# The output accumulated in memory, and the gathers of expert rows moved into the last expert, in a fused attention and mixture-of-experts block

**Profiler page.** The page is one execution under the profiler, slowest core; times in us unless marked ns, Lnnn a source line. Parts: engine busy times, 40 slices in busy tenths (PEclk is TensorE's granted clock), DMA queues, the critical chain, the costliest instruction groups (busy, mean ns, idle before and its releaser), DMA issues. The chain is left out here.

```text
span 1749.0 us, 28428 instructions
## 1 busy us (share of the span) xinstructions
PE 1560.7 (89%) x10412; PEld 962.2 (55%) x10413; DVE 915.9 (52%) x1089; ACT 827.4 (47%) x1547; POOL 515.7 (29%) x333
## 2 busy tenths in 40 slices
PE   6888999999999999999971499999999999999960
PEld 2665333333333333333351388888888888888850
DVE  4647869999999999999361011211211111121217
ACT  3531668888888888888850112112121211212212
POOL 0323011512111211111104650826625343441015
PEclk8988789999999999999985699999999999999985
DMA  6354454444444444430083511432404140401028
GB/s 224 121 113 102 67 147 78 73 97 97 98 97 97 97 98 98 97 67 3 2 336 120 218 47 34 170 135 69 171 33 168 34 170 30 174 30 54 18 94 320
DMA packets 71997, 188.04 MB, mean 108 GB/s; under 512 B 10664, under 2 KB 13016, under 8 KB 70116
## 3 DMA queue, kind: packets, MB, share of 16 engines
q1 hardware_dynamic: 55556, 149.59, 32.1%
q10 hardware_dynamic: 11232, 20.45, 3.5%
q0 software_dynamic: 5120, 16.78, 2.6%
HBM read 127.49 MB, written 58.22 MB: 106 GB/s over the span
## 5 line engine op out<-in xcount | busy, mean ns | idle before, releaser
L795 DVE TENSOR_REDUCE arena<-psum 128x1 f32<-128x1024 f32 x512 | 624.5, 1221 | 79.9 <-PE psum L965 74.3
L668 ACT ACTIVATE arena<-psum 128x512 f32<-128x512 f32 x1024 | 555.8, 597 | 102.8 <-PE psum L1041 88.8
L1507 PE MATMUL psum<-w_parts,xT_parts 128*128 x1872 | 449.0, 396 | 2.9 <-DVE xT_parts L1630 1.7
L1507 PEld LDWEIGHTS psum<-w_parts,xT_parts 128*128 128x128 f32 x1872 | 347.7, 189 | 73.8 <-issue 3.5
L1057 PE MATMUL psum<-arena 128*32 128x256 f32 x4096 | 332.7, 397 | 8.6 <-ACT arena L639 8.2
L1041 PE MATMUL psum<-stack_q,stack_k 50*128 50x512 f32 x1024 | 271.8, 507 | 3.2 <-DMA stack_q<-shift_low 2.9
L965 PE MATMUL psum<-stack_k,stack_q 48*128 48x512 f32 x1024 | 221.6, 413 | 7.5 <-DVE arena L795 6.6
L1041 PEld LDWEIGHTS psum<-stack_q,stack_k 50*128 50x128 f32 x1024 | 106.1, 186 | 220.5 <-ACT arena L668 195.9
L1642 DVE TENSOR_TENSOR hidden<-hidden,psum 128x512 f32<-128x512 f32 x78 | 53.7, 688 | 295.0 <-PE psum L1507 295.0
L1636 DVE TENSOR_TENSOR hiddenT_parts<-psum,hiddenT_parts 128x512 fp32r<-128x512 f32 x78 | 53.9, 692 | 257.9 <-ACT hiddenT_parts L1588 257.9
L1057 PEld LDWEIGHTS psum<-arena 128*32 128x32 f32 x4096 | 82.5, 108 | 185.9 <-issue 126.8
(11 more groups left out here) (167 smaller groups left out, 1285.9 us busy)
## 6 DMA issues: line engine op xcount, KB each, us to landing
w_raw<-in_w SPq DMA_DIRECT2D x14, 2048.0 KB, 10.0
stack_q<-q_parts SPq DMA_DIRECT2D x96, 256.0 KB
w_parts<-first_parts SPq DMA_DIRECT2D x2, 5120.0 KB, 22.4
slots_x<-arena SPq DMA_DIRECT2D x13, 768.0 KB, 4.1
x_rows<-slots_x ACTq DMA_DIRECT2D x39, 256.0 KB, 2.7
slots_y<-y_rows ACTq DMA_DIRECT2D x39, 256.0 KB, 2.0
rest_raw<-in_wo SPq DMA_DIRECT2D x8, 1024.0 KB, 6.1
w_raw<-in_wo SPq DMA_DIRECT2D x7, 1024.0 KB, 5.4
```

What stands on the lines that cost most here:

```text
L668: nc.scalar.activation(probs[s % 2][:, half, h, :], unit_bank(unit), ACT.Exp, scale=DH ** -0.5).then_inc(unit_free, 1)
L795: nc.vector.tensor_reduce(peaks[:, g % 2, column:column + 1], slots[slot_of(p)].rearrange("p b n -> p (b n)"), AX, ALU.max, negate=True).t ...
L1507: last = nc.tensor.matmul(ps, xT[:, u, x_part, k, :], parts[:, buffer, at:at + CHUNK], start=k + p == 0, stop=k == KD - 1 and p == 2)
```

**Starting point.**

| what | before |
|---|---|
| time, median of 3 | 1745.66 us (1745.05 to 1766.17) |
| the profiled execution's own time | 1750.83 us |
| its span | 1749.0 us |
| mean granted TensorE clock | 0.938 |
| TensorE busy | 1560.7 us (89%) |
| VectorE busy | 915.9 us (52%) |
| ScalarE busy | 827.4 us (47%) |
| GpSimd busy | 515.7 us (29%) |

**Task.**

```python
x = x + ga * attention(layernorm(x) * (1 + ca) + sa)
h = layernorm(x) * (1 + cb) + sb
top_logits, top_idx = top_k(h @ gate_w, 2)
top_w = softmax(top_logits)                      # two shares for each token
for e in range(8):                               # out is summed over the experts
    y = (silu(h @ w0[e]) * (h @ w1[e])) @ wo[e]  # 512 -> 1024 -> 512
    out = out + cw[:, e:e + 1] * y               # cw is top_w where e was chosen, else 0
x = x + gb * out
```

**Modification.** The residual stream after attention is stored straight into the output tensor instead of into `x1`. `combine` goes away as a stage. Its work moves to the end of `experts`: of a token's two slots the lower one is gathered as soon as the rows of all experts but the last are stored, and scaled; the upper one is gathered when `y_out` shows that `total` tiles, the filled ones, are stored. GpSimd combines 6 token tiles, VectorE the other 10, and GpSimd adds all 16 to the output by transfers with `accum_op=ALU.add`. For this `slots` are sorted by minimum and maximum, and the shares with them; as the two experts of a token differ, the lower slot never lies in the last expert. `slots_y` is cleared during attention, as `slots_x` was.

```diff
                 if g < SLOT_TILES // 3:
-                    clear_slots(g)
+                    clear_slots(dram.slots_x, g)
+                else:
+                    for n in range(g - SLOT_TILES // 3, SLOT_TILES // 3, GROUPS - SLOT_TILES // 3):
+                        clear_slots(dram.slots_y, n)
...
-            sp.dma_start(dram.x1.rearrange("(i p) d -> p i d", p=P), m.x[:, :, :]).then_inc(x1_kept, 16)
+            sp.dma_start(dram.out.rearrange("(i p) d -> p i d", p=P), m.x[:, :, :]).then_inc(x1_kept, 16)
...
+            own.done(nc.vector.tensor_reduce(total_f, counts, AX, ALU.add))
+            own.sync()
+            own.done(nc.vector.tensor_copy(m.total[:, :], total_f))
...
+            own.done(nc.vector.tensor_tensor(m.slots[:, 0, :], slot_f, slot_g, ALU.min))
+            own.done(nc.vector.tensor_tensor(m.slots[:, 1, :], slot_f, slot_g, ALU.max))
             own.sync()
             dve.sem_inc(m.slots_ready, 1)
...
+    lower, upper = (core.at(n * TILES * D, [TILES, D]) for n in range(2))
+    POOL_TILES = 6
...
+            sp.dma_start(gate_b, dram.gate_b[0].partition_broadcast(P)).then_inc(gate_b_loaded, 16)
+            sp.wait_ge(y_out, 16 * tiles + 1)
+            sp.sem_inc(rows_stored, 1)
+            total = sp.value_load(m.total[0:1, 0:1], min_val=1, max_val=SLOT_TILES)
+            sp.wait_ge(y_out, 16 * total + 1)
+            sp.sem_inc(rows_stored, 1)
...
+            def gather(to, j, i):
+                return nc.gpsimd.indirect_dma_start(
+                    out=to[:, i, :], out_offset=None, in_=dram.slots_y,
+                    in_offset=bass.IndirectOffsetOnAxis(ap=m.slots[:, j, i:i + 1], axis=0))
+            def scale(of, j, i):
+                return nc.gpsimd.tensor_scalar(of[:, i, :], of[:, i, :], m.share[:, j, i:i + 1], None, ALU.mult)
+            def add_to_output(i):
+                pool.dma_start(out[:, i, :], upper[:, i, :], accum_op=ALU.add).then_inc(stored, 16)
+
+            pool.wait_ge(rows_stored, 1)
+            for i in range(TILES):
+                gather(lower, 0, i).then_inc(lower_gathered, 16)
+            pool.wait_ge(lower_gathered, 16 * TILES)
+            pool.wait_ge(gate_b_loaded, 16)
+            for i in range(TILES):
+                scale(lower, 0, i)
+            pool.drain().then_inc(lower_scaled, 1)
+            pool.wait_ge(rows_stored, 2)
+            for i in range(TILES):
+                gather(upper, 1, i).then_inc(upper_gathered[i // 2], 16)
+            for n in range(POOL_TILES // 2):
+                pool.wait_ge(upper_gathered[n], 32)
+                for i in (2 * n, 2 * n + 1):
+                    scale(upper, 1, i)
+                pool.drain()
+                for i in (2 * n, 2 * n + 1):
+                    nc.gpsimd.tensor_tensor(upper[:, i, :], upper[:, i, :], lower[:, i, :], ALU.add)
+                pool.drain()
+                for i in (2 * n, 2 * n + 1):
+                    nc.gpsimd.tensor_tensor(upper[:, i, :], upper[:, i, :], gate_b[:, i // TPB, :], ALU.mult)
+                pool.drain()
+                for i in (2 * n, 2 * n + 1):
+                    add_to_output(i)
+            for i in range(POOL_TILES, TILES):
+                pool.wait_ge(combined, i + 1 - POOL_TILES)
+                add_to_output(i)
+            pool.wait_ge(stored, 16 * TILES)
...
             for c in range(2):
                 hidden_low(SLOT_TILES - 1, c)
 
-def combine(nc, core, m, dram):
...
+            dve.wait_ge(lower_scaled, 1)
+            own = Chain(dve, dve_own)
+            for i in range(POOL_TILES, TILES):
+                dve.wait_ge(upper_gathered[i // 2], 32)
+                own.done(nc.vector.scalar_tensor_tensor(upper[:, i, :], upper[:, i, :], m.share[:, 1, i:i + 1],
+                                                        lower[:, i, :], ALU.mult, ALU.add))
                 own.sync()
+                nc.vector.tensor_tensor(upper[:, i, :], upper[:, i, :], gate_b[:, i // TPB, :],
+                                        ALU.mult).then_inc(combined, 1)
```

More of the change, by code:

```diff
@@ L353, in spread_gates, with clear_slots @@
                     sp.dma_start(to, dram.gates_a[n].partition_broadcast(P)).then_inc(gates_spread, 16)
-            def clear_slots(g):
-                rows = dram.slots_x.rearrange("(r p) d -> p r d", p=P)[:, 3 * g:3 * g + 3, :]
+            def clear_slots(of, g):
+                rows = of.rearrange("(r p) d -> p r d", p=P)[:, 3 * g:3 * g + 3, :]
                 sp.dma_start(rows, zeros[:, None, :].to_broadcast([P, 3, D])).then_inc(slots_zeroed, 16)
@@ L404, in _ @@
             sp.wait_ge(gate_b_stored, 16)
-            sp.wait_ge(slots_zeroed, 16 * (SLOT_TILES // 3))
+            sp.wait_ge(slots_zeroed, 16 * 2 * (SLOT_TILES // 3))
             for u in range(2):
@@ L1141, in route @@
     tile_f = core.at(AT_STAGE + 3120 + SLOT_TILES * 7, [SLOT_TILES])
+    slot_g = core.at(AT_STAGE + 3120 + SLOT_TILES * 8, [TILES])
+    total_f = core.at(AT_STAGE + 3136 + SLOT_TILES * 8, [1])
     (var_ready, std_ready, h_ready, h_kept, hT_psum, hT_ready, across_psum, across_ready, logit_psum, logit_used, diff_ready,
@@ L1276, in _ @@
             own.sync()
-            for j, one_hot in enumerate((pick1, pick2)):
+            for one_hot, of in ((pick1, slot_f), (pick2, slot_g)):
                 own.done(nc.vector.tensor_tensor(masked, one_hot, base, ALU.mult))
                 own.sync()
-                own.done(nc.vector.tensor_reduce(slot_f, masked, AX, ALU.add))
+                own.done(nc.vector.tensor_reduce(of, masked, AX, ALU.add))
                 own.sync()
-                own.done(nc.vector.tensor_copy(m.slots[:, j, :], slot_f))
+            own.done(nc.vector.tensor_tensor(m.slots[:, 0, :], slot_f, slot_g, ALU.min))
+            own.done(nc.vector.tensor_tensor(m.slots[:, 1, :], slot_f, slot_g, ALU.max))
             own.sync()
             dve.sem_inc(m.slots_ready, 1)
+            own.done(nc.vector.tensor_tensor(expo, slot_f, slot_g, ALU.is_lt))
+            own.sync()
+            own.done(nc.vector.tensor_scalar(top2, expo, -1.0, 1.0, ALU.mult, ALU.add))
+            own.sync()
+            for j, (with_first, with_second) in enumerate(((expo, top2), (top2, expo))):
+                own.done(nc.vector.tensor_tensor(m.share[:, j, :], m.choice[:, 0, :], with_first, ALU.mult))
+                own.done(nc.vector.tensor_tensor(top1, m.choice[:, 1, :], with_second, ALU.mult))
+                own.sync()
+                own.done(nc.vector.tensor_tensor(m.share[:, j, :], m.share[:, j, :], top1, ALU.add))
+                own.sync()
         @block.scalar
@@ L1437, in experts @@
                               "hidden_ready", "hidT_psum", "hidT_ready", "y_psum", "y_ready"))
+    lower, upper = (core.at(n * TILES * D, [TILES, D]) for n in range(2))
+    gate_b = core.at(2 * TILES * D, [BATCH, D])
+    rows_stored, gate_b_loaded, lower_gathered, lower_scaled, combined, stored, dve_own = (
+        core.sem(n) for n in ("rows_stored", "gate_b_loaded", "lower_gathered", "lower_scaled", "combined", "stored", "dve_own_d"))
+    upper_gathered = [core.sem(f"upper_gathered{n}") for n in range(TILES // 2)]
+    POOL_TILES = 6
     slots_x = dram.slots_x.rearrange("(r p) d -> r p d", p=P)
@@ L1480, in _ @@
                 cut_rest(e)
+            out = dram.out.rearrange("(i p) d -> p i d", p=P)
+            def gather(to, j, i):
[34 more added lines that the diff above has]
+            pool.wait_ge(stored, 16 * TILES)
         @block.tensor
@@ L1592, in store @@
                 act.wait_ge(y_psum, r + 2)
-                wait(act, y_out, 16 * r)
+                act.wait_ge(y_out, 16 * r + 1)
                 nc.scalar.copy(y_rows[:, :], ps_y).then_inc(y_ready, 1)
@@ L1605, in step @@
                 store(r - 1)
+            act.sem_inc(y_out, 1)
             load_rows(0, 0)
@@ L1622, in _ @@
             store(SLOT_TILES - 1)
-            act.wait_ge(y_out, 16 * SLOT_TILES)
+            act.wait_ge(y_out, 16 * SLOT_TILES + 1)
         @block.vector
@@ L1662, in _ @@
                 hidden_low(SLOT_TILES - 1, c)
-def combine(nc, core, m, dram):
[L1666 to L1702, removed]
-                own.sync()
[L1704 to L1722, removed]
@@ L1758, in build @@
         m.slots = core.sb("slots", [P, 2, TILES], I32)
+        m.share = core.sb("share", [P, 2, TILES])
         m.starts = core.sb("starts", [P, EXPERTS], I32)
+        m.total = core.sb("total", [P, 1], I32)
         m.tile_expert = core.sb("tile_expert", [P, SLOT_TILES], I32)
@@ L1776, in build @@
         experts(nc, core, m, dram)
-        combine(nc, core, m, dram)
 def kernel(**inputs):
@@ L1807 @@
     dram.mod_b = nc.dram_tensor("mod_b", (BATCH, 3, D), F32, kind="Internal").ap()
-    dram.x1 = nc.dram_tensor("x1", (BATCH * SEQ, D), F32, kind="Internal").ap()
     dram.out = nc.dram_tensor("out", (BATCH * SEQ, D), F32, kind="ExternalOutput").ap()
```

**Effect.** Change in run time: -1.4%.

| what | before | after |
|---|---|---|
| time, median of 4 | 1745.36 us (1744.21 to 1766.17) | 1727.3 us (1726.52 to 1728.45) |
| ratio | | 0.9863, 95% interval 0.9817 to 0.9909 |
| the profiled execution's own time | 1750.83 us | 1727.01 us |
| its span | 1749.0 us | 1725.2 us |
| TensorE busy | 1560.7 us | 1558.6 us |

What follows compares the result with a forecast made beforehand. TensorE bounds the expert loop, with a serial tail of about 57 us behind it. GpSimd's chain to 1699, ten adding transfers to 1712, landing near 1715: 34 us under 1749, two taken back. Predicted 1714 us, range 1703 to 1733.

Steps and rivals of the forecast that it cites:

- 36 filled tiles: Expert loop: at 17.8 us a tile the last expert starts at tile 32 and takes four; tile 35 stored at about 1651.
- The lower rows are hidden: Lower rows start near 1589 on GpSimd; 16 gathers at 1.3 us and 16 scalings at about 0.6 end at 1621.
- Sixteen gathers at 1.3 us: GpSimd's upper path: sixteen gathers of upper rows at 1.3 us each, ending at 1672.
- GpSimd's six tiles, with their six adding transfers, in 27 us: After the gathers: one scaling (0.6 us) and two two-input operations (1.2 each) per tile, drains, transfers at 1.3, to 1699.
- VectorE has its ten tiles after 15 us: VectorE, free at about 1687, has its ten token tiles combined by 1702.
- Ten more adding transfers at 1.3 us of issue, and the last landing 3 us later: End of the tail: the ten other adding transfers take 13 us, to 1712, and the last lands near 1715.
- Two us for clearing and waits: Attention and routing: two us of the 34 us gain taken back for clearing and waits there.
- the case of 37 filled tiles: One more filled tile than assumed: everything comes 18 us later and the gain is about 15 us.
- The way to a slower kernel that was named: Adding transfers to the output take 4.4 us each, serially from 1681: 16 end at about 1751, time 1750; slower by over 2%: 0.03.

**Why the prediction was right in its direction and 13 us too low.**

The change was forecast to gain 32 us of 1745.66 and gained 18.1. The main cause of the outcome: the gathers of each token's upper row start 45 us before the expert loop's last result tile is in memory instead of after it, and this is worth 42.8 us, but the new combining chain is 24.9 us longer than the old one. With the early start alone undone, the tail from the copy of result tile 37 to the end was 90.5 us, against 47.8 with the change and 65.6 before it. What kept the gain below the forecast: GpSimd issues the adding transfers in the order of its program, so tiles that VectorE had finished waited behind GpSimd's own arithmetic until 1703 us, and twelve transfers then went out in one burst, at no more than 207 GB/s.

All times after the copy of result tile 37 are compared as distances from it, as the whole expert loop came 6 us earlier in this execution.

- **36 filled tiles: right.** The number was inferred from the spacing of the result tiles and an even split for the last expert. The upper gathers started 32.1 us before the copy of tile 37, forecast 32.4.
- **The lower rows are hidden: right, with a wrong price.** Sixteen scalings took 24.7 us, 1.54 us each, where 0.6 was estimated from a cast. They ended 14 us before the upper rows were wanted, so it cost nothing there.
- **Sixteen gathers at 1.3 us: right**, 1.26 us from start to start while the expert loop ran. With the early start undone the last of them fell beside VectorE's combining and were 1.39 apart.
- **GpSimd's six tiles, with their six adding transfers, in 27 us: the step that failed first.** From the last gather to the issue of the sixth add it took 39.9 us. Scaling is the largest part: 10.7 us where 3.6 was reckoned. A cast moves 2,048 columns in 1.90 us, and this is no price for a multiplication by a column of shares: 1.56 us for 512. The two-input operations took 18.3 us where 14.4 was reckoned: 1.27 us each while VectorE was not yet combining, which the estimate had right, and up to 1.76 us, the mean of a pair, beside VectorE's combining. The gaps around the drains add up to 6.6 us where about 1.2 was left for them, and the six issues held it for 4.3 where 7.8 was reckoned.
- **VectorE has its ten tiles after 15 us: too early by 8 us.** The forecast has them 18.6 us after the copy of tile 37, the trace 26.6; from VectorE's first operation to its last it took 23.7 us. With GpSimd's arithmetic removed its two operations took 0.74 and 0.69 us; beside it they averaged 1.24 and 1.17. The Trainium skill, page "SBUF — State Buffer", section "Who interferes with whom", says that a VectorE instruction with two SBUF inputs contends with a GpSimd instruction that reads SBUF. The trace agrees: both engines slow down, and only in the stretch in which both work on SBUF tiles. This wasn't what set the end: VectorE finished at 1704.0, and the burst, in which its last tile was the twelfth of twelve, had begun at 1703.3.
- **Ten more adding transfers at 1.3 us of issue, and the last landing 3 us later: the other step that failed.** They are issued in 0.89 us each, faster than forecast, but the queues need 1.3 us for each. Issue was taken as the limit; drain is: from the issue of the sixth transfer to the end 16 us were forecast and 20.1 measured. From the burst to the end of the span it took 21.9 us. With plain stores in their place, which leave the residual out, it took 12.1 us, and the tail fell from 47.8 to 34.4 us.
- **Two us for clearing and waits: less.** From the end of attention to the first scatter the changed kernel took 0.9 us more, and from there to the copy of tile 37 it took 0.8 us less.

The forecast sum had GpSimd's end and the transfers one behind the other and so had the right form; it missed 13 us in GpSimd's six tiles and 4 in the drain, less 0.8 gained at the gathers (31.6 us of tail forecast, 47.8 measured). That these two aren't independent only the runs showed. With all 16 tiles given to VectorE the tail was 33.9 us; with plain stores 34.4; with both 30.9. With all tiles on VectorE and the adds held until the last was combined it was 53.7, though GpSimd computed nothing beside it. And with four tiles on GpSimd instead of six it was 36.5. So the loss is a backlog of finished tiles, times the time that each takes to drain.

That 1727.3 lies in the range of 1703 to 1733 is in part luck. Its slow side matched the case of 37 filled tiles, for which a gain of about 15 us was reckoned. There were 36, as assumed, and the missing 13 us came from GpSimd's arithmetic, its gaps and the drain, for which no range was stated.

The way to a slower kernel that was named, adding transfers of 4.4 us each one after another, didn't come: they overlap, and one takes 1.3 us of the queues. Left open is why GpSimd waits 1.2 to 1.9 us behind its scaling in the later pairs where adding transfers precede it, and 0.3 us where plain ones do.

**What to carry to other kernels.**

When a tail is moved under the main loop, price the new tail as if it stood alone: here it was 24.9 us longer, and only the 42.8 us of early start made it a gain. An engine that both computed and issued transfers for another held the other's finished work back here; give such an engine as little arithmetic as lets the transfers flow (four tiles instead of six took 11 us off the tail). For a transfer that adds, reckon the drain and not only the issue, and take its rate from a stretch where such transfers run.

**What the runs showed of the hardware.**

- Transfers that add to memory drained at 185 to 207 GB/s once the queues were full (145 and 176 GB/s in the first 6 us of the changed kernel's burst), plain ones from the same tiles at up to 369 GB/s. In packets, the 16 adding transfers made 2,304 on the software queue, 16 plain ones 1,280.
- GpSimd's 128x512 float32 operations, alone: 1.27 us with two inputs, 1.54 to 1.56 us for a multiplication by one value per partition, which has only one large input. The Trainium skill, page "GPSIMD Engine Reference", section "Elementwise — side-by-side cycle accounting", gives 4,497 ns for an addition of two inputs of 2,048 columns; the trace before has 4.60 us for a subtraction of that size, which agrees within 3%.
- The start of the expert loop moves by up to 20 us between executions of code that is the same up to there. In the changed kernel the stretch of attention from 200 to 300 us ran at a granted clock of 0.97, in the variant with plain stores at 0.73, and the routing's first scatter started at 930.2 and at 948.0. So the second spent more of that stretch at 1.2 GHz, the lower of TensorE's two levels, and did 719 matmuls in it and not 898. At the 933 of the next 100 us, where the clock was 1.00, that is 19 us of work by estimate, about as much as the first scatter was late. The timed runs go the same way: those with plain stores took from 1714.81 us at a mean clock of 0.951 to 1737.38 at 0.932. What sets the clock in that stretch wasn't tried. The two rows, each from its kernel:

```profile
200.00:300.00 100.00, 98.62 (x898) 36.83 (x896) 86.69 (x75) 83.16 (x161) 10.62 (x18) 0.97 0.63 126
```

```profile
200.00:300.00 100.00, 99.15 (x719) 34.68 (x711) 68.69 (x60) 66.33 (x129) 7.82 (x13) 0.73 0.52 105
```

- The last result tile came 10.0 us after the one before it in the changed kernel, with late upper rows and with four tiles on GpSimd, and 8.4 us before the change and in the other variants. In the changed kernel the granted clock was 0.66 from 1680 to 1685, in the middle of that step, and with late upper rows it was 0.50 from 1691 to 1693; before the change and with VectorE combining all tiles it stayed at 1.00 through the step. The step isn't on the path that ended last, and why the clock fell in some kernels and not in others stays open.
